# Routing with eight consecutive tokens to a partition, norm scalars on VectorE, and a combine shared by ScalarE and VectorE

## The edit

Partition p now holds the tokens 8p to 8p + 7 of a chunk instead of every 128th, in all loads and stores of x, r, the result rows and the output. The places are counted first along the eight tokens of a partition and then over the partitions before it, with two other constant matrices. The scalars of both norms are taken on VectorE in both mixtures, those of r and of x in one chain of thirteen steps on wider operands; the steps ahead (statistics, mix, scalars) come behind the routing of a chunk instead of before it. GpSimd keeps the scatters alone. In f = 0 the fill of the first slots is issued after three loads of x instead of four, half of its zeros is made by VectorE, and the other fills are issued behind all loads of x. In the combine ScalarE multiplies the second expert's rows with their weights, in place, and VectorE adds the whole group of 128x1024 in one operation; ScalarE's layer norm of f = 0 comes one group later. The loops over the groups on ScalarE are unrolled.

```diff
-    x_v = x_src.rearrange("(c t p) d -> c p t d", p=P, t=CT)
+    x_v = x_src.rearrange("(c p t) d -> c p t d", p=P, t=CT)
...
+            KINDS = 1 if mix is None else 2
+            stats = sb1("stats", [P, 2, KINDS, CT, 6])
+            mv = sb1("mv", [P, 2, KINDS, CT, 2])
+            rstd = sb1("rstd", [P, 2, KINDS, CT])
+            nmr = sb1("nmr", [P, 2, KINDS, CT])
...
-                fills = ([(xe_fill[0], z, empty, xe_filled[0]) for z in range(5)]
-                         + [(y_fill, z, zeros, y_filled) for z in range(8)]
-                         + [(xe_fill[1], z, empty, xe_filled[1]) for z in range(5)])
-                per = -(-(len(fills) - 5) // (NCH - 3))
-                fill_with = {c: fills[5 + (c - 3) * per:5 + (c - 2) * per] for c in range(3, NCH)}
-                fill_with[2] = fills[:5]
+                first_fill = [(xe_fill[0], z, empty, xe_filled[0]) for z in range(5)]
+                later_fill = ([(y_fill, z, zeros, y_filled) for z in range(8)]
+                              + [(xe_fill[1], z, empty, xe_filled[1]) for z in range(5)])
...
-                r_v = r_src.rearrange("(c t p) d -> c p t d", p=P, t=CT)
+                r_v = r_src.rearrange("(c p t) d -> c p t d", p=P, t=CT)
...
-                        if c >= XA:
-                            own_wait(sp, spare_s, x_seen, c - XA + 1)
-                        sp.dma_start(X[:, c * CT:(c + 1) * CT, :], x_v[c]).then_inc(x_loaded[c % XA], 16)
+                        sp.dma_start(X[:, c * CT:(c + 1) * CT, :], x_v[c]).then_inc(x_loaded[c], 16)
                     def load_r(c):
                         if c >= 2:
@@ -271,18 +268,22 @@
                         sp.dma_start(nw_b[:], nw.partition_broadcast(P)).then_inc(nwb_loaded, 16)
                         sp.dma_start(nb_b[:], nb.partition_broadcast(P)).then_inc(nwb_loaded, 16)
                         load_r(1)
-                    for c in range(1, XA):
+                    load_x(1)
+                    load_x(2)
+                    if f == 0:
+                        sp.wait_ge(empty_ready, 3)
+                        for dst, z, src, filled in first_fill:
+                            sp.dma_start(dst[z], src[:]).then_inc(filled, 16)
+                    if mix is not None:
+                        load_r(2)
+                    for c in range(3, NCH):
                         load_x(c)
-                    if f == 0:
-                        sp.wait_ge(zeros_ready, 3)
-                    for c in range(2, NCH):
-                        if f == 0:
-                            for dst, z, src, filled in fill_with[c]:
-                                sp.dma_start(dst[z], src[:]).then_inc(filled, 16)
                         if mix is not None:
                             load_r(c)
-                        if c + 2 >= XA and c + 2 < NCH:
-                            load_x(c + 2)
+                    if f == 0:
+                        sp.wait_ge(zeros_ready, 1)
+                        for dst, z, src, filled in later_fill:
+                            sp.dma_start(dst[z], src[:]).then_inc(filled, 16)
                     sp.dma_start(b1[:], w["b1"]).then_inc(b1_loaded, 16)
                     sp.dma_start(b2[:], w["b2"].partition_broadcast(P)).then_inc(b2_loaded, 16)
...
                     def residual_norm(c, par):
-                        act.wait_ge(pool_rln, 4 * c + 4)
+                        act.wait_ge(r_scalars, c + 1)
                         act.wait_ge(rn_free, c + 1)
                         for t in range(CT):
                             k = bass.ds(c * CT + t, 1)
                             ins = nc.scalar.activation(rn[:, par, t, :], R[:, k, :], ACT.Identity,
-                                                       bias=r_nmr[:, par, t:t + 1], scale=r_rstd[:, par, t:t + 1])
+                                                       bias=nmr[:, 1 - par, 1, t:t + 1],
+                                                       scale=rstd[:, 1 - par, 1, t:t + 1])
                         ins.then_inc(rn_ready, 1)
                     def normalise(c, par):
-                        act.wait_ge(pool_ln, 4 * c + 4)
+                        act.wait_ge(x_scalars, c + 1)
                         for t in range(CT):
                             k = bass.ds(c * CT + t, 1)
                             ins = nc.scalar.activation(xg[:, par, t, :], X[:, k, :], ACT.Identity,
-                                                       bias=nmr[:, par, t:t + 1], scale=rstd[:, par, t:t + 1])
+                                                       bias=nmr[:, par, 0, t:t + 1],
+                                                       scale=rstd[:, par, 0, t:t + 1])
...
                         nc.scalar.copy(xnT[:], PT[:]).then_inc(xnT_ready, 1)
+                        if mix is not None and within(c, 2):
+                            residual_norm(c + 2, par)
...
-                        if mix is not None and within(c, 3):
-                            residual_norm(c + 3, 1 - par)
...
-                        residual_norm(2, 0)
...
-                            nc.tensor.matmul(POS[:].rearrange(flat), ones_b[:], counts[:].rearrange(flat),
+                            nc.tensor.matmul(POS[:].rearrange(flat), ident_b[:], counts[:].rearrange(flat),
                                              start=True, stop=False)
                             nc.tensor.matmul(POS[:], ones_b[:],
                                              carry[:].unsqueeze(2).to_broadcast([P, E, CT]),
                                              start=False, stop=False)
-                            nc.tensor.matmul(POS[:].rearrange(flat), neg_tri[:], chosen[:].rearrange(flat),
+                            nc.tensor.matmul(POS[:], before_b[:],
+                                             counts[:, :, CT - 1:CT].to_broadcast([P, E, CT]),
                                              start=False, stop=True).then_inc(pos_ready, 1)
...
-                    def statistics(src, st, dst, st_done, done, used, c, j, par):
...
+                    def statistics(src, c, q, kind, st_done, done):
                         for t in range(CT):
-                            ins = nc.vector.bn_stats(st[:, par, t, :], src[:, bass.ds(c * CT + t, 1), :])
+                            ins = nc.vector.bn_stats(stats[:, q, kind, t, :], src[:, bass.ds(c * CT + t, 1), :])
                         ins.then_inc(st_done, 1)
                         own_wait(dve, spare_d, st_done, c + 1)
                         for t in range(CT):
-                            ins = nc.vector.bn_aggr(dst[:, par, t, :], st[:, par, t, :])
+                            ins = nc.vector.bn_aggr(mv[:, q, kind, t, :], stats[:, q, kind, t, :])
                         ins.then_inc(done, 1)
...
-                    def token_scalars(c, j, par):
...
+                    def scalars(q, x_chunk=None, r_chunk=None):
+                        if x_chunk is not None:
+                            own_wait(dve, spare_d, mv_done, x_chunk + 1)
+                            if x_chunk >= 2:
+                                own_wait(dve, spare_d, xn_ready, x_chunk - 1)
+                        if r_chunk is not None:
+                            own_wait(dve, spare_d, rmv_done, r_chunk + 1)
+                            if r_chunk >= 2:
+                                own_wait(dve, spare_d, rn_ready, r_chunk - 1)
+                        k = slice(0 if x_chunk is not None else 1, 1 if r_chunk is None else 2)
+                        ch = Chain(dve, newton, NEWTON_STEPS * next(chains))
+                        m, ve, hb, gs, qq = mv[:, q, k], var_eps[:, k], half_bits[:, k], guess[:, k], ysq[:, k]
+                        y, n = rstd[:, q, k], nmr[:, q, k]
+                        ch.step(v.tensor_scalar(ve, m[:, :, :, 1], EPS, None, ALU.add))
                         ch.wait()
-                        ch.step(v.tensor_scalar(half_bits[:, par], ve.bitcast(I32), 1, None, ALU.arith_shift_right))
+                        ch.step(v.tensor_scalar(hb, ve.bitcast(I32), 1, None, ALU.arith_shift_right))
...
+                        ch.step(v.tensor_scalar(gs, hb, -1.0, float(0x5f3759df), ALU.mult, ALU.add))
                         ch.wait()
                         for it in range(3):
-                            src = guess[:, par].bitcast(F32) if it == 0 else y
-                            ch.step(v.tensor_tensor(q, src, src, ALU.mult))
+                            src = gs.bitcast(F32) if it == 0 else y
+                            ch.step(v.tensor_tensor(qq, src, src, ALU.mult))
                             ch.wait()
-                            ch.step(v.scalar_tensor_tensor(q, q, -0.5, ve, ALU.mult, ALU.mult))
+                            ch.step(v.scalar_tensor_tensor(qq, qq, -0.5, ve, ALU.mult, ALU.mult))
                             ch.wait()
-                            ch.step(v.scalar_tensor_tensor(y, q, 1.5, src, ALU.add, ALU.mult))
```

(184 more changed lines are left out.)

11 lines of the change are left out of this document (2 added, 9 removed).

## What the kernel has to compute

```python
def ffn(xt):
    logits = xt @ gate_w + gate_b
    top_w, top_i = top_k(softmax(logits), 2)
    w = top_w / sum(top_w)
    pos = cumsum(one_hot(top_i.reshape(-1), E)) - 1     # place of each choice with its expert, in token order
    valid = pos < C                                      # later choices are dropped
    xe = zeros(E, C, D); xe[expert, pos] += x
    ye = gelu(xe @ w1 + b1) @ w2 + b2
    return sum_k ye[expert_k, pos_k] * valid_k * w_k
x = x + 0.5 * ffn(layernorm(x))
x = x + layernorm(mamba2(layernorm(x))) * norm_w + norm_b
x = x + 0.5 * ffn(layernorm(x))
```

## Where the time went without the edit

| what | us |
|---|---|
| time, median of three runs | 3038.5 |
| the profiled execution's own time | 3037.42 |
| its span in the profile | 3035.7 |
| f = 0: first scatter of routing starts, last one starts | 52.0, 226.6 |
| f = 0: combine, first load issued to last store of r issued | 565.1 to 637.3 |
| f = 1: load of the gate matrix issued, early in routing | 2394.5 |
| f = 1: first scatter starts, last one starts | 2449.8, 2648.0 |
| f = 1: combine, first load issued to the end of the span | 2977.6 to 3035.7 |
| one scatter on GpSimd, start to start | 1.28 |
| scalars of two norms on GpSimd between two chunks of f = 1, end of a scatter to the start of the next | 6.6 |
| VectorE, f = 1, start of the mix of a chunk to the end of its statistics | 6.4 |
| VectorE, statistics of a chunk of r | 2.4 |
| VectorE, the thirteen steps for one norm (f = 0) | 2.7 |
| VectorE, eight weight-and-add operations of 128x128 | 2.19 |
| VectorE, one sum of 128x1024 | 1.23 |
| ScalarE, eight activations of 128x128 | 3.18 |

### Profiler output for the unedited kernel

The page is one execution under the profiler, slowest core; times in us unless marked ns, Lnnn a source line. Parts: engine busy times, 40 slices in busy tenths (PEclk is TensorE's granted clock), DMA queues, the critical chain, the costliest instruction groups (busy, mean ns, idle before and its releaser), DMA issues. The chain is left out here.

```text
span 3035.7 us, 42390 instructions
## 1 busy us (share of the span) xinstructions
PE 2136.3 (70%) x11440; PEld 1516.9 (50%) x11440; DVE 2141.9 (71%) x3755; ACT 1581.4 (52%) x2423; POOL 2338.3 (77%) x1493
## 2 busy tenths in 40 slices
PE   2217999237888888888888878888887322199990
PEld 2215777114555555555555555555555222177770
DVE  6431222439999999999999999999999676212214
ACT  2212333237677776767677776777766243133330
POOL 3673666419999999999999999999999467646661
PEclk9999999668999999999999999999998655599995
DMA  9704444545655665655656665565556431034436
GB/s 309 222 28 110 114 109 109 146 125 163 180 175 171 182 170 180 177 178 175 180 172 176 173 171 177 169 180 169 165 178 174 110 112 32 25 99 109 110 94 170
DMA packets 402323, 452.89 MB, mean 149 GB/s; under 512 B 47588, under 2 KB 253088, under 8 KB 399968
## 3 DMA queue, kind: packets, MB, share of 16 engines
q1 hardware_dynamic: 361632, 420.75, 48.8%
q0 software_dynamic: 30720, 24.63, 3.0%
q10 hardware_dynamic: 9856, 6.29, 0.7%
HBM read 375.18 MB, written 88.83 MB: 153 GB/s over the span
## 5 line engine op out<-in xcount | busy, mean ns | idle before, releaser
L1511 POOL TENSOR_TENSOR Hst<-Hst,Cb 128x1024 f32<-128x1024 f32 x512 | 1197.3, 2363 | 29.6 <-DVE Hst L1440 24.1
L1440 DVE TENSOR_TENSOR_SCAN Hst<-dA,DBX 128x512 f32<-128x512 f32 x768 | 890.7, 1200 | 8.6 <-ACT dA L1371 8.6
L1643 PE MATMUL Y_a<-ident,Hst 128*128 128x128 f32 x4096 | 545.0, 288 | 95.7 <-POOL Hst L1511 95.6
L790 POOL DMA_INDIRECT y_rows<-ye,rows_out x320 | 392.7, 1227 | 261.5 <-DVE ye L764 181.3
L1643 PEld LDWEIGHTS Y_a<-ident,Hst 128*128 128x128 f32 x4096 | 487.7, 148 | 195.4 <-POOL Hst L1511 115.9
L1434 DVE TENSOR_TENSOR DBX<-DTX,Bb 128x512 f32<-128x512 f32 x768 | 487.8, 680 | 45.6 <-ACT DTX L1320 32.7
L1371 ACT ACTIVATE dA<-dt,lt 128x511 f32<-128x511 f32 x768 | 488.9, 710 | 12.0 <-ACT dblT L1285 10.8
L735 ACT ACTIVATE hT<-H,b 128x615 f32<-128x615 f32 x256 | 197.9, 773 | 386.9 <-PE H L715 382.4
L572 POOL DMA_INDIRECT xe_slots<-xn,sidx x256 | 258.5, 1010 | 145.4 <-issue 124.6
L1327 ACT ACTIVATE DBX<-dt,lt 128x512 f32<-128x512 f32 x256 | 177.1, 692 | 298.1 <-DVE Hst L1440 298.1
L700 PE MATMUL Y<-w,hT 128*128 128x128 f32 (+1 forms) x2560 | 318.0, 276 | 2.1 <-DVE ye L764 2.1
(11 more groups left out here) (156 smaller groups left out, 2785.9 us busy)
## 6 DMA issues: line engine op xcount, KB each, us to landing
Cb<-bc_rows SPq DMA_DIRECT2D x512, 256.0 KB, 3.8
Bb<-bc_rows SPq DMA_DIRECT2D x384, 256.0 KB, 3.7
w<-in_w SPq DMA_DIRECT2D x128, 256.0 KB, 4.0
Bs<-bc_rows SPq DMA_DIRECT2D x128, 256.0 KB, 5.4
xe_slots<-empty SPq DMA_DIRECT2D x10, 1983.4 KB, 23.8
xe<-xe_slots SPq DMA_DIRECT2D x64, 258.0 KB
yk<-y_rows SPq DMA_DIRECT2D x32, 512.0 KB, 6.5
y_rows<-zeros SPq DMA_DIRECT2D x8, 1024.0 KB, 12.5
```

What stands on the lines that cost most here:

```text
L790: nc.gpsimd.indirect_dma_start(out=y_rows, in_=ye[0:n, q, s, :], in_offset=None, out_offset=bass.IndirectOffsetOnAxis(ap=rows_out[0:n, q, ...
L1440: v_.tensor_tensor_scan(H[:, n % RH, h, :], dA[:, m % RA, h, :], DBX[:, h, :], 0.0, ALU.mult, ALU.add).then_inc(scanned, 1)
L1511: g_.tensor_tensor(H[:, n % RH], H[:, n % RH], Cb[:, s, :].unsqueeze(1).to_broadcast([P, EH, L]), ALU.mult).then_inc(h_times_c, 1)
L1643: ins = mm(Y[:, t, h * P:(h + 1) * P], H[:, n % RH, h, t * P:(t + 1) * P], ident[:], is_transpose=True, start=False, stop=(n == NST - 1 an ...
```

## Timing with the edit

Run time stayed within half a per cent, down by 0.48%.

The changed kernel takes 3018.93 us, median of 14 runs (3014.61 to 3032.03); the kernel before takes 3037.31 us, median of 14 (3029.97 to 3040.0). The ratio of all runs is 0.9952, 95% interval 0.994 to 0.9963. So the kernel is faster by 18 us between the medians, or 15 us by the ratio, and not by the 46 of the prediction. The profiled execution took 3022.31 us, with a span of 3020.5.

What follows compares the result with a forecast made beforehand. GpSimd was taken to bound both routings, DMA the f = 1 combine, DMA and VectorE the f = 0 combine. Sum: 3038.5 - 29 - 6 - 8 - 4 = 2991.5 us; predicted 2992, range 2972 to 3013.

Steps and rivals of the forecast that it cites:

- The second routing: Routing in f = 1: VectorE sets the pace at 22.8 us a chunk instead of GpSimd's 27.6; last scatter about 29 us earlier.
- The chain from the logits over ScalarE: Routing in f = 1, slower case: this chain keeps a chunk near 27 us, only the combine gains; slower by over 0.3%: 0.03.
- The combines: Combine stages of both layers: f = 1 gains 8 us, f = 0 gains 4 us.
- the second combine: Combine of f = 1: bound by DMA; longer pieces bring a group from 6.3 us near 5.2, -8 us.
- The first combine: Combine of f = 0: bound by DMA and VectorE; VectorE loses 1 us per group, ScalarE needs about 6.8 of 7.35: -4 us.
- the experts and the Mamba stage stay as they are: Stages outside routing and combine: the change does not act there, predicted difference 0.
- The first routing: Routing in f = 0: fill issued about 3 us earlier, loads lighter, first scatter 6 us earlier: -6 us.
- GpSimd's stall ahead of the fourth chunk: Routing in f = 0: the stall of 7.6 us on slow landings was expected to stay.
- another danger: Routing in f = 0, slower case: 18 MB of fills in one block delay scatter landings by 25 us; slower by over 0.3%: 0.03.

## Afterwards

### Why the kernel became faster, and why by less than forecast

The change makes the kernel faster by 18 us between the medians (ratio 0.9952, 0.994 to 0.9963), where 46 were forecast. In the profiles the second routing and the two combines gain 43.7 us. Two losses take 30 us of that back: 18.5 us in the Mamba stage, where a loop that was not edited moved to a place in the program at which its code is loaded again in each pass, and 11.3 us in the first routing, which starts later instead of earlier.

**The second routing: right in mechanism, 24.6 us of 29.** It was argued that GpSimd sets the pace there, with 27.6 us a chunk, and that VectorE would set it at 22.8 once the norm scalars are off GpSimd. The profile shows a pace of 23.4, with GpSimd waiting 2.8 us a chunk for VectorE's slots: 18.1 us less between the first and the last scatter. The chain from the logits over ScalarE, named as what could keep a chunk near 27 us, did not do so. The first scatter was to come 5 us earlier and came 6.5 earlier. What was missed is about half a microsecond a chunk of short waits between VectorE's pieces, 1.1 us on the step after them, and 1.4 us in the sixteen scatters of the last chunk, which took 20.6 us from first to last.

**The combines: larger than forecast, 19.1 us instead of 12.** The forecast took the second combine as bound by DMA, with 0.92 of the engines' time for only 249 GB/s, and expected longer pieces to bring a group from 6.3 to 5.2 us. With 4 KB instead of 512 B in a piece it moved its 12.6 MB in 3,456 packets instead of 24,960, at 268 GB/s and a share of 0.76. Its loads of result rows were issued every 5.2 us instead of every 6.2, and it took 47.5 us instead of 58.1, where 8 us less had been forecast. How much of this the longer pieces gave is not shown, as VectorE's work on a group, for which the next loads wait, also fell from 4.5 to 3.5 us, a term that the forecast left out here. The first combine took 68.6 us instead of 77.1, forecast 4 us. Its ScalarE weights eight tiles in 2.44 us, not in the 3.18 on which the forecast rested.

**The step that failed most: "the experts and the Mamba stage stay as they are".** The experts did, within 1.6 us. The Mamba stage, with the same code, the same loads and the same stores, grew by 18.5 us (1751.3 to 1769.8). The forecast had put this term at nothing, with no other reason than that the change acts in routing and combine. The cause is the place of a loop in VectorE's program. The loop of the first layer has 318 instructions; the change made VectorE's program 36 instructions shorter ahead of it, and from then on code was loaded anew in each pass: 26 pieces of code instead of 2 in that stretch, five waits of up to 2.8 us on VectorE, and five sequences of about 56.2 us instead of 52.6.

This was shown both ways. With 36 empty instructions (semaphore increments on VectorE ahead of the first combine) put into the changed kernel, both loops lay where they had been, the waits of the first layer were gone, the stage took 1752.4 us, and the kernel 3006.1 us. With 220 empty instructions put into the kernel before, which is the changed place plus 256, the same five waits came up without the change. The stage took 1766.5 us, and the kernel 3066.9 us, 31 more than before; 14.5 us of that is what the empty instructions cost in the first combine. With 64 in the changed kernel neither loop was loaded anew, the stage took 1738.2 us, and the kernel 2987.1 us, ratio 0.9843 (0.9827 to 0.986). The kernel before had always paid for this in its second layer: its trace had five waits of up to 3.0 us there, which the prediction did not look at. So some 14 us of this last result are not the change's own.

The Trainium skill (Runtime: NRT & Kernel Launch, Instruction fetch mechanics) says that a taken branch whose target is outside of the code kept at hand forces a load before execution can go on. The traces agree: the waits come once a pass, with loads on the code queue. The same section gives pieces of 16 KiB, two of which are kept; here the queue whose loads came and went with VectorE's waits moved pieces of 8 KB (0.21 MB in 26), while a second code queue moved 16 KB a piece (0.56 MB in 34). Two kept pieces of 256 instructions, as the section counts them, would let a loop of 318 run free from 195 of 256 beginnings, in one unbroken stretch (an estimate from its figures); the runs leave such a stretch fewer than 100, as 191 and 35 modulo 256 stalled and only 211 to 255 between them ran free. The measurement decides.

**The first routing: wrong in sign, +11.3 us instead of -6.** It was forecast that the first slots would be filled earlier, as one load less stands before the fill, and that GpSimd's stall ahead of the fourth chunk stays at 7.6 us. The half of the zeros that moved to VectorE stands behind the wait for the gate's bias in VectorE's order. It was begun at 10.5 us, and the first fill was issued at 12.8 us instead of 9.6. The first scatter came 2.2 us later and the stall grew to 16.8 us. With the zeroing alone moved ahead of that wait, the fill was issued at 6.5 us, and the first scatter came at 47.1 us, which is about what the forecast had meant. The last one came 14.4 us earlier than in the changed kernel (11 us or more earlier than in each of three executions of its routing code), and the kernel took 3010.9 us, ratio 0.9922 (0.9906 to 0.9939).

The prediction had named another danger here, that 18 MB of fills in one block delay the scatters. The order of the fills is not the cause: with fills and loads by turns again the kernel took 3019.9 us. What stays open is the stall. Even with the early start the scatters took 176.3 us from first to last, against 167.3 to 174.5 in three executions of the old routing, and the stall differed by 5 us and more between executions of one and the same routing code.

**What the change is worth by itself.** With the loops at the same places as before, the changed kernel stands at 0.9914 of the kernel before (0.9892 to 0.9936). That is 26 us by the ratio and 29 us between the medians of 3035.5 and 3006.1. The forecast of 46 was too high for that comparison too, mostly by the first routing, where the last scatter started 7.8 us later than before instead of 6 earlier.

### What to carry to other kernels

Count the instructions of each engine ahead of a long loop, and its length, before and after a change: a change far from the loop can make it load its code in every pass, and a few empty instructions can take that away. A kernel that "did not change" in a stage should still be compared there by its own marks, here the loads of r once per sequence. When work moves to another engine, read what that engine waits for ahead of the place: a memset of 2.25 us stood behind a wait of 6.7 us for a load that it did not need. Before the size of a stage's gain or loss is explained from one profile, see how far the stage differs between executions of the same code: the end of the first routing moved by 6 to 12 us, the Mamba stage by less than 1.

### What the runs showed of the hardware

A loop of 318 instructions on VectorE ran with or without loads of its code as only the number of empty instructions ahead of it was changed; a pass with loads cost 2.3 to 3.8 us more per two sequences of 105 us. Beginnings that ran free lay at 83 to 127 modulo 128, those that stalled at 19 to 63. Empty semaphore increments on VectorE followed each other every 93 ns (220 of them in 21.1 us), but for two that came after 0.49 and 0.47 us, 128 instructions apart. ScalarE's scaling of eight 128x128 tiles took 2.44 us without a bias tile, against 3.18 us for eight that add a bias from a tile.
